# A wait on GpSimd's scaling of queries and keys for VectorE's division of the probabilities two tiles back

## The chip, the cores and the metric

The kernel runs on one core of a Trainium2 chip. Its time is the device time of that core in microseconds (us), the median of three runs. Five engines share the work: TensorE (PE) multiplies, VectorE (DVE), ScalarE (ACT) and GpSimd (POOL) work element by element, and SyncE (SP) issues the transfers. Each engine runs its own instructions in order; between engines only semaphores hold an instruction back.

## The reference

Two macaron halves (a two-layer transformer with local attention and a gated feed-forward, added at half weight) stand around a state-space mixer. The input is 2 x 1024 tokens of 128 features.

```python
def _layer(x, wqkv, qs, ksc, wo, lg, lb, w1, b1, w2, b2):
    h = shift_token(x)
    q, k, v = jnp.split(h @ wqkv, 3, axis=-1)
    q, k, v = (to_heads(q), to_heads(k), to_heads(v))
    q = l2norm(q) * qs
    k = l2norm(k) * ksc
    q, k = rotary_xpos(q, k)
    o = local_attention(q, k, v)      # softmax over a window of 128 keys
    x = x + o.transpose(0, 2, 1, 3).reshape(b, n, INNER) @ wo
    h = layernorm(shift_token(x)) * lg + lb
    a, g = jnp.split(h @ w1 + b1, 2, axis=-1)
    return x + (a * jax.nn.gelu(g, approximate=False)) @ w2 + b2
...
x = x + 0.5 * _L0_ffn_ref(_layernorm(x, axis=-1), ...)    # two such layers
x = x + _L0_attn_ref(_layernorm(x, axis=-1), ...)         # the mixer
x = x + 0.5 * _L0_ffn_ref(_layernorm(x, axis=-1), ...)    # two such layers again
```

## The kernel before, in words

Each macaron half runs 32 tiles of 128 tokens (16 a layer, two layers) through a pipeline that is written out by hand: a loop over steps `k`, in which each engine does its part of several tiles at once. In the names below `i` is the tile of one macaron (0 to 31) and `t` the tile of the whole program (0 to 63); tiles 0 to 31 belong to the first macaron, 32 to 63 to the second. The order on each engine is the order of the code, and semaphores tie the engines together. What the prediction touches, for tile `i`:

- TensorE, step `i`: queries and keys (L475, L478). VectorE then multiplies them by the rotary tables out of PSUM (`rotate`, L879 to L881, six instructions). ScalarE squares the rotated tile's projections (L765, held back until `rotate` has been done), and VectorE sums the squares (L912) and clips them (L920).
- GpSimd, step `i`: `add_halves` (L1036) adds the two products of `rotate`, `inverse_norm` (L1043) raises the sums to the power -0.5, and `scale` (L1051) multiplies the rotated queries and keys by it into `qkn`, one of two buffers.
- TensorE, step `i + 2`: transposes of `qkn` (L498, L505), ScalarE copies them (L751, L757), scores (L520, L531). VectorE takes the row maxima (L890), ScalarE the exponentials with their sums (L800).
- VectorE, start of step `i + 3`: `recip` takes the reciprocal of the sums (L899) and divides the probabilities in two instructions of 128 x 512 (L902), in place in SBUF; the second one raises `s_pn`. Then TensorE transposes the probabilities (L546, L555), ScalarE copies them (L772, behind the squares of the newer tile on its queue), and TensorE makes the context (L575) and one step later the output projection (L592).

On VectorE a step goes: division of tile `k - 3`, rotation of tile `k`, row maximum of tile `k - 2`, sum of squares of tile `k`, small work, and then other work that the step carries. In the first macaron that other work is the building of tables for the mixer (L1161 to L1291); in every fourth step it is the gate of a feed-forward chunk (L438), whose matmuls (L418, L424) TensorE does at that place in both macarons. The variance of a layer norm (L368) comes every fourth step too.

Of the kernel before, what the change touches and what calls it, by code (L numbers as in the profile page):

```python
# [67 lines left out]
def bc(ap, shape):  # L68
    return ap.to_broadcast(list(shape))
# [10 lines left out]
def build(nc, ins, kpad, rotd, out):  # L80
    with ExitStack() as ctx:
# [3 lines left out]
        def sem(name):  # L85
            return ctx.enter_context(nc.semaphore(name))
# [180 lines left out]
        s_pn = sem("s_pn")  # L267
# [71 lines left out]
        def live(i):  # L339
            return 0 <= i < RUN  # L340
# [29 lines left out]
        def norm_pow(pool, n):  # L370
            pool.wait_ge(s_vare, n + 1)
            if n > 3:
                pool.wait_ge(s_rb, n - 3)
            pool.tensor_tensor(rstd[:, n % 4, :], vare[:, n % 4, :], exp_half[:, 0:4], ALU.pow).then_inc(s_rstd, 1)  # L374
# [13 lines left out]
        def inner_norm(m, c):  # L388

            return NORMS * m + CHUNKS + c + (2 if m == 0 and c == LCHUNKS - 1 else 0)  # L390

        def norm_at(m, k):

            if k in (0, 2, 4):
                c = k // 2 + 1
                return NORMS * m + c, c, None
            if k % 4 == 0 and 8 <= k <= 4 * (LCHUNKS + 1):
                c = k // 4 - 2
                return inner_norm(m, c), None, c
            return None  # L400
# [628 lines left out]
        def macaron_pool(pool, m):  # L1029
            t0, n0 = RUN * m, NORMS * m  # L1030

            def add_halves(i):
                t = t0 + i
                pool.wait_ge(s_rq, t + 1)
                pool.wait_ge(s_rk, t + 1)
                pool.tensor_tensor(t1[t % 2], t1[t % 2], t2[t % 2], ALU.add).then_inc(s_add, 1)  # L1036

            def inverse_norm(i):
                t = t0 + i
                pool.wait_ge(s_cl, t + 1)  # L1040
                if t:
                    pool.wait_ge(s_qkn, t)
                pool.tensor_tensor(rn[:, :], smax[:, t % 2, :], exp_half[:, :], ALU.pow).then_inc(s_rn, 1)  # L1043

            def scale(i):
                t = t0 + i
                pool.wait_ge(s_rn, t + 1)
                pool.wait_ge(s_add, t + 1)
                if t > 1:
                    pool.wait_ge(s_tk, t - 1)  # L1050
                pool.tensor_tensor(qkn[t % 2].rearrange("p (h d) -> p h d", d=DH),  # L1051
                                   t1[t % 2].rearrange("p (h d) -> p h d", d=DH),
                                   bc(rn[:, :].unsqueeze(2), (P, 2 * H, DH)), ALU.mult).then_inc(s_qkn, 1)

            norm_pow(pool, n0)
            if m == 0:
                rotary(pool, 1)
            for k in range(STEPS):
                if live(k):
                    add_halves(k)  # L1060
                if norm_at(m, k) is not None:
                    norm_pow(pool, norm_at(m, k)[0])
                if m == 0 and k == 33:
                    norm_pow(pool, MIX_N[0])
                    norm_pow(pool, MIX_N[1])
                if live(k):
                    inverse_norm(k)
                    scale(k)
            norm_pow(pool, inner_norm(m, LCHUNKS - 1))
# [223 lines left out]
        def rotary(eng, l):  # L1293

            eng.wait_ge(s_raw, 48)
            for tab, raw, to, fro in ((rot_a, raw_c, slice(0, DH), slice(0, DH)),
                                      (rot_b, raw_s, slice(0, 32), slice(32, 64)),
                                      (rot_b, raw_s, slice(32, 64), slice(0, 32))):
                last = eng.tensor_tensor(tab[:, l, :, :, to], raw[:, :, :, to],
                                         bc(qks[:, l, :, fro].unsqueeze(1), (P, SEQ_TILES, 2, to.stop - to.start)),  # L1300
                                         ALU.mult)
            last.then_inc(s_rotl[l], 1)
# [544 lines left out]
```

## Time and profile before

| what | value |
|---|---|
| median of three runs | 890.23 us (888.07 to 891.22) |
| profiled execution, its own time | 891.91 us |
| profiled execution, span from first to last instruction | 890.0 us |
| mean granted TensorE clock | 0.982 of full speed |
| busy: PE, DVE, ACT, POOL | 812.6, 625.4, 588.0, 508.5 us |

Durations are taken from the profiled execution alone; its own time is its span and 1.9 us around it. The first macaron ends at about 380 us, the second begins at about 517 us, and the mixer lies between. Busy time of one engine overlaps that of the others; what counts is where an engine that is needed next stands idle.

### The profile page before, as it was taken

Reading aid. Unit: us, or ns where it says so; the run is one execution under the profiler, and the core shown is the slowest. Engines: PE = TensorE matmul, PEld = TensorE weight load, DVE = VectorE, ACT = ScalarE, POOL = GpSimd, SP = SyncE. Lnnn points to the kernel's source line nnn. Section 1 sums busy time; section 2 is a strip of 40 time slices with the busy share of each in tenths; the row PEclk is TensorE's granted clock in tenths of the full one; section 3 lists DMA queues with packets and bytes.
Section 4 is the critical chain, followed back from the end, with each engine's and each line's share of the span. In section 5 each row is a group of like instructions: output and inputs, shape, how many; then the busy total and the mean of one; then the engine's idle time right before and its main releaser. Section 6 shows DMA issues by size and latency. Waiting matters only on the chain. (4 is left out here: it accounts for less than half of the span.)

```text
span 890.0 us, 22946 instructions
## 1 busy us (share of the span) xinstructions
PE 812.6 (91%) x8866; PEld 539.7 (61%) x8866; DVE 625.4 (70%) x1230; ACT 588.0 (66%) x1749; POOL 508.5 (57%) x239
## 2 busy tenths in 40 slices
PE   4789999999999998988878968999999999999986
PEld 2466757566666665754557635766767666666652
DVE  3798969888999988537154357786767767686632
ACT  1467888787878787723531227877878787878750
POOL 4877858585858586102000058886858586766700
PEclk9899999999999999999999979999999999999998
DMA  6233412111111111037386411211211112120210
GB/s 210 61 79 84 144 25 49 36 37 38 37 42 32 38 25 38 13 84 195 105 231 167 167 36 38 48 38 37 49 29 46 36 37 49 24 47 17 49 37 24
DMA packets 55840, 57.31 MB, mean 64 GB/s; under 512 B 5386, under 2 KB 40628, under 8 KB 55348
## 3 DMA queue, kind: packets, MB, share of 16 engines
q1 hardware_dynamic: 55732, 55.84, 24.0%
q8 instruction: 71, 1.16, 0.5%
q14 instruction: 37, 0.30, 0.1%
HBM read 27.25 MB, written 3.41 MB: 34 GB/s over the span
## 5 line engine op out<-in xcount | busy, mean ns | idle before, releaser
L1036 POOL TENSOR_TENSOR arena<-arena 128x1024 f32<-128x1024 f32 x64 | 151.1, 2361 | 145.1 <-DVE arena L881 145.0
L1043 POOL TENSOR_TENSOR rn<-smax,exp_half 128x16 f32<-128x16 f32 x64 | 187.6, 2932 | 20.7 <-DVE smax L920 18.2
L800 ACT ACTIVATE arena<-bank,mx 128x128 f32<-128x128 f32 x512 | 181.2, 407 | 1.0 <-DVE mx L890 1.0
L374 POOL TENSOR_TENSOR rstd<-vare,exp_half 128x4 f32<-128x4 f32 x28 | 29.5, 1054 | 191.9 <-DVE vare L368 191.9
L1051 POOL TENSOR_TENSOR arena<-arena,rn 128x1024 f32<-128x1024 f32 x64 | 129.1, 2018 | 5.0
L800 ACT ACTIVATION_READ_ACCUMULATOR arena<-bank,mx 128x1 f32 x512 | 126.8, 248 | 0.0
L879 DVE TENSOR_TENSOR arena<-bank,arena 128x512 f32<-128x512 f32 x128 | 87.3, 682 | 15.9 <-PE bank L475 15.0
L781 ACT ACTIVATE vk<-bank 128x512 f32<-128x512 f32 x64 | 38.2, 597 | 87.7 <-PE bank L486 87.7
L902 DVE TENSOR_TENSOR arena<-arena,rsum 128x512 f32<-128x512 f32 x128 | 94.2, 777 | 2.2
L890 DVE TENSOR_REDUCE mx<-bank 128x4 f32<-128x512 f32 x128 | 82.1, 682 | 16.9 <-PE bank L531 15.8
L418 PE MATMUL bank<-arena,w 128*128 128x512 f32 (+1 forms) x192 | 90.3, 616 | 2.5 <-DVE xa L385 0.9
L575 PE MATMUL bank<-arena,vk 128*64 128x64 f32 x2048 | 76.5, 227 | 14.1 <-ACT arena L772 7.9
L765 ACT ACTIVATE arena<-bank 128x512 f32<-128x512 f32 x128 | 72.3, 600 | 24.6 <-DVE arena L881 24.3
L575 PEld LDWEIGHTS bank<-arena,vk 128*64 128x64 f32 x2048 | 68.7, 138 | 23.3 <-ACT arena L772 11.1
L912 DVE TENSOR_REDUCE ssum<-arena 128x16 f32<-128x1024 f32 x64 | 77.3, 1208 | 7.2 <-ACT arena L765 6.7
L475 PE MATMUL bank<-arena 128*128 128x512 f32 x128 | 70.9, 637 | 7.7 <-issue 3.9
L438 DVE SCALAR_TENSOR_TENSOR arena<-bank,b1c,arena 128x512 f32<-128x512 f32 (+1 forms) x48 | 34.6, 746 | 58.7 <-ACT arena L431 58.7
L772 ACT ACTIVATE arena<-bank 128x512 f32<-128x512 f32 x128 | 69.8, 604 | 7.7 <-PE bank L546 7.7
L486 PE MATMUL bank<-arena 128*128 128x512 f32 x128 | 67.1, 606 | 5.9 <-ACT arena L751 5.6
L592 PE MATMUL bank<-arena,wo 128*128 128x128 f32 x512 | 69.1, 278 | 1.5 <-ACT arena L789 1.5
L478 PE MATMUL bank<-arena 128*128 128x512 f32 x128 | 69.3, 624 | 0.0
L592 PEld LDWEIGHTS bank<-arena,wo 128*128 128x128 f32 x512 | 63.3, 192 | 8.5 <-issue 6.8
(171 smaller groups left out, 1489.8 us busy)
## 6 DMA issues: line engine op xcount, KB each, us to landing
vk<-vk SPq DMA_DIRECT2D x128, 128.0 KB, 2.3
arena<-kpad SPq DMA_DIRECT2D x32, 512.0 KB, 7.1
arena<-xa SPq DMA_DIRECT2D x32, 128.0 KB, 2.3
arena<-xb SPq DMA_DIRECT2D x32, 128.0 KB, 2.3
arena<-in_wqkv SPq DMA_DIRECT2D x4, 768.0 KB, 4.9
rotd<-arena SPq DMA_DIRECT2D x1, 2048.0 KB, 7.3
arena<-rotd SPq DMA_DIRECT2D x2, 1024.0 KB, 8.9
x_main<-in_x SPq DMA_DIRECT2D x4, 256.0 KB, 4.4
```

The costliest lines, as they stand in the source:

```text
L418: last = pe.matmul(UP[f][g][0:w, :], w1[:, l, g * HID + at:g * HID + at + w], y, start=True, stop=True)
L575: last = pe.matmul(OB[DH * r:DH * (r + 1), j * P + WIN * w:j * P + WIN * (w + 1)], vv[:, h, :], pT[:, r, j, WIN * w:WIN * (w + 1)], start= ...
L592: last = pe.matmul(WO, wo[:, l, j, :], oT[:, j, :], start=(j == 0), stop=(j == 3), skip_group_check=True)
L765: act.activation(sq[t % 2][:, at:at + INNER], bk[:, :], ACT.Square).then_inc(s_to, 1)
L800: last = act.activation(prob[:, r, j, :], SC[r][:, j * P:(j + 1) * P], ACT.Exp, bias=mx[:, 4 * r + j:4 * r + j + 1], accum_out=esum[:, t % ...
L879: dve.tensor_tensor(o1, src, bc(ta.unsqueeze(1), (P, H, DH)), ALU.mult)
L890: last = dve.tensor_reduce(mx[:, 4 * r:4 * r + 4], SC[r][:, :].rearrange("p (h d) -> p h d", d=P), AX.X, ALU.max, negate=True)
L902: last = dve.tensor_tensor(prob[:, r, :, :], prob[:, r, :, :], bc(rsum[:, 4 * r:4 * r + 4].unsqueeze(2), (P, 4, P)), ALU.mult)
L912: dve.tensor_reduce(ssum[:, :], sq[t % 2].rearrange("p (h d) -> p h d", d=DH), AX.X, ALU.add).then_inc(s_ss, 1)
L1036: pool.tensor_tensor(t1[t % 2], t1[t % 2], t2[t % 2], ALU.add).then_inc(s_add, 1)
L1043: pool.tensor_tensor(rn[:, :], smax[:, t % 2, :], exp_half[:, :], ALU.pow).then_inc(s_rn, 1)
L1051: pool.tensor_tensor(qkn[t % 2].rearrange("p (h d) -> p h d", d=DH), t1[t % 2].rearrange("p (h d) -> p h d", d=DH), bc(rn[:, :].unsqueeze( ...
```

## The change

One wait is added in front of GpSimd's scaling of tile `i`: the semaphore `s_pn` must have been raised for tile `i - 2`, that is, VectorE must have written the second half of that tile's divided probabilities. `live(i - 2)` leaves out the first two tiles of each macaron, so 60 of the 64 scalings get the wait. The division of tile `i - 2` stands at the start of step `i + 1` on VectorE; the scaling of tile `i` is the last instruction of step `i` on GpSimd. No instruction is added, taken away or moved on any engine; behind the change the scaling's line is L1053.

```diff
@@ -1046,6 +1046,8 @@
                 t = t0 + i
                 pool.wait_ge(s_rn, t + 1)
                 pool.wait_ge(s_add, t + 1)
+                if live(i - 2):
+                    pool.wait_ge(s_pn, t - 1)
                 if t > 1:
                     pool.wait_ge(s_tk, t - 1)
                 pool.tensor_tensor(qkn[t % 2].rearrange("p (h d) -> p h d", d=DH),
```

## Rows read from the trace of the kernel before

**Rows 1.** The page, busy us of each engine (share) xinstructions

```profile
PE 812.6 (91%) x8866; PEld 539.7 (61%) x8866; DVE 625.4 (70%) x1230; ACT 588.0 (66%) x1749; POOL 508.5 (57%) x239
```

**Rows 2.** Windows: stretch, length; busy of PE, PEld, DVE, ACT, POOL; clock, DMA

```profile
171.71:214.39 42.68, 41.28 (x423) 27.26 (x422) 36.54 (x76) 33.44 (x104) 29.87 (x13) 1.00 0.16 37
...
661.53:703.19 41.66, 41.51 (x432) 27.70 (x429) 30.85 (x62) 33.70 (x104) 30.10 (x14) 1.00 0.17 39
```

**Rows 3.** Waits of PE, 170 to 352, then 566 to 838: total, times, longest

```profile
PE bank L575 <- ACT arena L772: 5.5, 5, 1.3
...
PE bank L575 <- issue: 1.0, 2, 0.5
```

**Rows 4.** L902 in 15 to 375, in 520 to 890; L1051: ns min/median/max

```profile
L902 DVE TENSOR_TENSOR arena<-arena,rsum 128x512 f32<-128x512 f32 x64 | 52.8, 866 | 1.1
...
L902 DVE TENSOR_TENSOR arena<-arena,rsum 128x512 f32<-128x512 f32 x64 | 41.4, 688 | 1.1
...
L1051 POOL TENSOR_TENSOR arena<-arena,rn x64: 1901/1907/2466, 30.3 to 839.0; 128x1024 f32<-128x1024 f32 x64
```

**Rows 5.** Timeline (start us, us taken), DVE and POOL, tile 18 and tile 47

```profile
214.42 3.00 DVE L902 TENSOR_TENSOR arena<-arena,rsum 128x512 f32<-128x512 f32 x2
...
214.73 2.15 POOL L1051 TENSOR_TENSOR arena<-arena,rn 128x1024 f32<-128x1024 f32 x1
...
671.39 1.29 DVE L902 TENSOR_TENSOR arena<-arena,rsum 128x512 f32<-128x512 f32 x2
...
672.38 2.06 POOL L1051 TENSOR_TENSOR arena<-arena,rn 128x1024 f32<-128x1024 f32 x1
```

**Rows 6.** Timeline of ACT and PE behind the division at 214.42; brackets: idle before, releaser

```profile
220.47 1.08 ACT L772 ACTIVATE arena<-bank 128x512 f32<-128x512 f32 x2
...
221.65 1.17 PE L575 MATMUL bank<-arena,vk 128*64 128x64 f32 x32 [0.89 <-ACT arena L772]
222.75 0.66 PE L498 MATMUL bank<-consts,arena 128*128 128x128 f32 x4
```

**Rows 7.** Timeline of POOL, DVE and PE around the scaling of tile 17

```profile
201.03 1.90 POOL L1051 TENSOR_TENSOR arena<-arena,rn 128x1024 f32<-128x1024 f32 x1
...
205.31 1.29 DVE L902 TENSOR_TENSOR arena<-arena,rsum 128x512 f32<-128x512 f32 x2
...
209.27 2.36 POOL L1036 TENSOR_TENSOR arena<-arena 128x1024 f32<-128x1024 f32 x1 [6.33 <-DVE arena L881]
...
213.96 0.66 PE L498 MATMUL bank<-consts,arena 128*128 128x128 f32 x4
```

**Rows 8.** Line L879, ns min/median/max, and one of it in the timeline

```profile
L879 DVE TENSOR_TENSOR arena<-bank,arena x128: 671/681/693, 19.6 to 831.7; 128x512 f32<-128x512 f32 x128
...
672.60 0.68 DVE L879 TENSOR_TENSOR arena<-bank,arena 128x512 f32<-128x512 f32 x1
```

**Rows 9.** Timeline of DVE and PE in the fifth step of the first macaron

```profile
55.56 2.76 DVE L902 TENSOR_TENSOR arena<-arena,rsum 128x512 f32<-128x512 f32 x2
...
63.29 0.15 DVE L368 TENSOR_SCALAR vare<-bank 128x4 f32<-128x4 f32 x1
...
58.38 0.66 PE L546 MATMUL bank<-consts,arena 128*128 128x128 f32 x4 [0.48 <-DVE arena L902]
...
63.59 2.00 PE L575 MATMUL bank<-arena,vk 128*64 128x64 f32 x32 [2.33 <-DVE vare L368]
```

**Rows 10.** Windows as in rows 2, and a PE wait that ends where the second begins

```profile
63.50:70.20 6.70, 6.61 (x44) 4.75 (x45) 4.94 (x9) 3.54 (x14) 5.80 (x3) 0.53 0.06 17
...
549.20:556.00 6.80, 6.66 (x76) 3.97 (x80) 5.09 (x12) 5.71 (x22) 5.60 (x3) 1.00 0.18 41
...
549.19 1.17 PE L575 MATMUL bank<-arena,vk 128*64 128x64 f32 x32 [1.89 <-ACT arena L772]
```

**Rows 11.** Timeline of DVE behind the stretch of low clock: its two waits for PE

```profile
69.30 0.69 DVE L879 TENSOR_TENSOR arena<-bank,arena 128x512 f32<-128x512 f32 x1 [1.66 <-PE bank L475]
...
73.02 1.29 DVE L890 TENSOR_REDUCE mx<-bank 128x4 f32<-128x512 f32 x2 [0.51 <-PE bank L531]
```

## The prediction

> **What bounds the kernel now.** I read the page first: TensorE is busy for 812.6 of 890.0 us [rows 1], so a wait of another engine counts only where TensorE then stands still. Second, the windows of one period of four tiles (one of them carries a feed-forward chunk): 42.68 us in the first macaron, 41.66 in the second, though TensorE is busy for the same 41.3 to 41.5 us in both [rows 2]. The first macaron has about 1 us a period in which TensorE waits. Third, the waits of TensorE over tiles 13 to 30 of the first macaron: one line only, five waits of the context matmuls (L575) for ScalarE's copies of the transposed probabilities (L772), 5.5 us together, the longest 1.3 [rows 3]. By the timeline they are 1.24, 0.89, 0.89, 1.25 and 1.24 us (sum 5.51). The second macaron has no wait for L772 in its corresponding tiles; its two of 0.5 us there lie in its first steps [rows 3], where the first macaron has them too.
>
> Fourth, what makes those copies late. VectorE's divisions (L902, two per tile) cost 52.8 us in the first macaron and 41.4 in the second, for the same 64 instructions [rows 4]. The 11.4 us sit in seven pairs: the first at 55.56 (tile 1's, beside the scaling of tile 3) takes 2.76 us [rows 9], the six beside the scalings of tiles 10, 14, 18, 22, 26 and 30 take 2.85 to 3.00; the one at tile 18 takes 3.00 and a plain pair 1.29 [rows 5]. In each of the seven GpSimd's scaling (L1051) is running: at 214.73 the scaling starts, 0.31 us after the pair of divisions; the second division ends at 217.42, 0.54 after the scaling does [rows 5]. The other order is there too: at 671.39 the divisions start, at 672.38 the scaling, and now the scaling is the longer one, 2.06 instead of 1.90 us, which is the 0.16 us by which it met the end of the divisions (minimum 1901 ns, maximum 2466) [rows 4, 5]. The two exclude each other, and whoever comes first makes the other wait.
>
> From there the chain is: division, rotation of queries and keys (L879 to L881), ScalarE's squares, which wait for the rotation, and behind them on ScalarE's queue the copies L772. At tile 18 the copies run from 220.47 for 1.08 us, and TensorE, out of work since 220.76, begins the context at 221.65, after 0.89 us idle [rows 6].
>
> **The change.** One wait on 60 of the 64 scalings: all but the first two of each macaron wait until the division of the tile two back has been done. No instruction is added, removed or reordered. Where both are ready together the division now always goes first.
>
> *What it removes.* The seven stretched divisions become pairs of 1.29 us. VectorE gets back 1.47 us in the first (2.76 less 1.29) and 1.56 to 1.71 in the six others, 11.4 in all. Of this only what TensorE waited for shortens the run. Five of the six: each wait of 0.89 to 1.25 us is shorter than the 1.56 to 1.71 that the division comes forward, and the second macaron, the same work on TensorE without a stretched division, has no such wait. I count all 5.51 us. The sixth (tile 10, at 128.7 us) has no TensorE wait behind it, so 0. The seventh lies in the first steps, where VectorE is the bound: it is busy without a pause from its division at 55.56 to beyond the variance at 63.29, and for that variance (L368) TensorE waits 2.33 us, to 63.59 [rows 9]. All of this comes 1.47 us earlier: TensorE starts at 62.12, and I count 1.47. Sum so far 6.98 us.
>
> *The clock.* After that wait of 2.33 us the granted clock of 63.50 to 70.20 us is 0.53, so nearly all of it at 1.2 GHz, TensorE running 6.61 of 6.70 us [rows 10]. TensorE then keeps VectorE waiting twice, 1.66 us before a rotation and 0.51 before a row maximum [rows 11], 2.17 together. The changed kernel waits less here: TensorE's work before the wait moves by 0.48 (its own wait for the stretched division [rows 9]), the end of the wait by 1.47, so 2.33 becomes 1.34. What does the clock do after 1.34? Bounds: nothing returned (0), or both of VectorE's waits (2.17). The nearest row is the same step of the second macaron: a wait of 1.89 us, and 549.20 to 556.00 at clock 1.00 [rows 10]. I take 2.17 as the likelier for this execution, and keep 0 for the range.
>
> *What it adds.* The scaling starts later, by 0.1 to 0.6 us in most tiles, 2.5 to 3.2 in the seven, and 5.57 where a feed-forward chunk holds VectorE's division back: at tile 17 the scaling ran from 201.03, and the divisions only from 205.31 to 206.60 [rows 7]. Behind it on GpSimd stands the sum of the halves of the next tile (L1036); it waits for the rotation, which on VectorE follows that very division and takes 2.5 us, while the scaling takes 1.90. At tile 17 the sum starts at 209.27 after 6.33 us idle [rows 7]; the scaling moved to about 206.75 ends near 208.65. So the sum isn't delayed, and neither is the power behind it (L1043). The consumer is TensorE's transposes (L498): at tile 17 they start at 213.96 [rows 7], 5.3 us after the new end; at tile 18 at 222.75 [rows 6], where the scaling, behind a division that now ends at 215.71, is done by 217.8, 4.1 us ahead even of transposes that come 0.89 earlier. Of the 60 tiles this one has the least cover: from the scaling's end at 216.88 to 222.75 are 5.87 us, less the 2.69 from its old start to the stretched division's end leaves 3.2. I cost the wait at nothing; its cover is those 3.2 us or more, and an overrun would cost the overrun itself, per tile.
>
> *The new neighbours.* The scaling now lies beside the rotations every time. Is that a new collision? They overlap in most tiles already: at 672.60 a rotation runs in 0.68 us beside the scaling of 672.38 [rows 5, 8]. All 128 of L879 took 671 to 693 ns [rows 8]. So no cost. What the rotations have that the divisions haven't is an operand in PSUM.
>
> [...]
>
> **Sum.** The profiled execution took 891.91 us (span 890.0, 1.9 around it). 891.91 - 6.98 - 2.17 = 882.8; with no clock returned 884.9. The profiled one is 1.68 us above the median of the three timed runs (890.23; they spread over 888.07 to 891.22, about the size of one such slow stretch). If the median run didn't have the slow stretch, 890.23 - 6.98 = 883.2. Both readings meet near 883.0, which I predict.
>
> **The rivals.**
> *A second wait right behind (not much faster).* Take the division away and L575 could meet another wait: the second copy also needs the second group of transposes, and ScalarE's exponentials fill the rest of its queue. For it: in the first macaron VectorE has table work that the second lacks (36.54 against 30.85 us busy in a period [rows 2]). Against it: that leaves 6 us free in a period. If half of the 6.98 comes back as such waits and the clock returns nothing: 891.91 - 3.5 = 888.4, or 886.7 against the median.
> *Nothing that can be told.* TensorE's waits are covered by something that I took for a follower, so that VectorE only idles 11.4 us more: 890. Against it is the second macaron's period.
> *Slower.* The scaling takes the rotations' place as the partner in the lock: if it held them up, VectorE would lose up to 1.90 us in each of 60 tiles, and by the five waits (0.89 to 1.25 us of TensorE for 1.56 to 1.71 of VectorE) about 1 us a tile, 60 us in all, so about 940. It decides from 7 tiles on. Rows 8 speak plainly against it.
> *GpSimd's chain becomes the tighter one (slower as well).* GpSimd is busy 30.10 us in a period of four tiles [rows 2], 7.5 a tile. It decides once a late scaling overruns its cover of 3.2 us; by 0.5 us in each of 60 tiles it would cost 30 us, 913 after the 9.15 gained. Against it: 11.6 us of the 41.66 are idle on it [rows 2], and its sum of halves waits for the rotation anyway [rows 7]. [...]
>
> **How the numbers follow.** Forecast (stalls gone, waits returned, clock or not): 0.78, time 880 to 885.5. Half returned: 0.10, 885.5 to 888.4. Nothing: 0.08. The two slower rivals together: 0.04. A change of 0.3%, 2.7 us, is about what a measurement of this kernel can tell from none, so faster means under 887.5: all of the first and most of the second, 0.87; same 0.09; slower 0.04. The range reaches down to 880.0 (the 9.15 us of both terms from 889.15, midway between the lowest timed run and the median) and up to 887.0, into the half returned.
>
> **What would show it.** Right: no division L902 over 0.75 us (64 in 41.4 us in the first macaron too); five waits of L575 for L772 gone; scalings beside a division, of 2.06 us and more, gone; periods of 41.7 us in the first macaron. The granted clock behind the wait that was at 63.59 tells the last term. Wrong: a wait of L498 for L1053, rotations above 0.7 us, or periods that stay at 42.7 with a new releaser of L575.

## The result and the profile after

The changed kernel takes 883.27 us in the median of five runs (879.67 to 884.88), the kernel before 891.04 in five (888.07 to 894.88): ratio 0.9901, 95% interval 0.9877 to 0.9925, so 8.8 us or 1.0% faster by the ratio (6.7 to 11.0 by its interval; the two medians lie 7.8 us apart). Gains in timed runs are worked out from the ratios in the same way below. The forecast was 883.0, faster. The profiled execution took 883.27 us, its span 881.3.

From the page, the busy time of the engines and two of the costliest groups (busy us, mean ns, then the idle time before them and its releaser):

```profile
PE 810.2 (92%) x8866; PEld 538.0 (61%) x8866; DVE 614.4 (70%) x1230; ACT 587.6 (67%) x1749; POOL 501.3 (57%) x239
...
L1053 POOL TENSOR_TENSOR arena<-arena,rn 128x1024 f32<-128x1024 f32 x64 | 121.9, 1905 | 99.1 <-DVE arena L902 96.5
...
L902 DVE TENSOR_TENSOR arena<-arena,rsum 128x512 f32<-128x512 f32 x128 | 82.8, 688 | 2.2
```

VectorE is busy for 11.0 us less (625.4 before [rows 1]). The divisions now take 82.8 us in both macarons together, where they took 52.8 and 41.4 [rows 4]; GpSimd's scaling now waits 96.5 us for them, and costs nothing by it. The two lines by themselves, minimum, median and maximum in ns:

```profile
L902 DVE TENSOR_TENSOR arena<-arena,rsum x128: 682/689/694, 45.8 to 847.2; 128x512 f32<-128x512 f32 x128
...
L1053 POOL TENSOR_TENSOR arena<-arena,rn x64: 1901/1905/1909, 31.0 to 832.2; 128x1024 f32<-128x1024 f32 x64
...
L879 DVE TENSOR_TENSOR arena<-bank,arena x128: 676/681/692, 20.3 to 824.3; 128x512 f32<-128x512 f32 x128
```

No division and no scaling is stretched any more, on either side of the exclusion; the rotations run as before [rows 8], though 58 of the 60 scalings now lie beside one (the last of each macaron has no rotation behind its division).

The scaling of tile 18 in the timeline of DVE, POOL and PE, which answers to [rows 5, 6]:

```profile
209.65 1.29 DVE L902 TENSOR_TENSOR arena<-arena,rsum 128x512 f32<-128x512 f32 x2
211.25 0.69 DVE L879 TENSOR_TENSOR arena<-bank,arena 128x512 f32<-128x512 f32 x1 [0.31 <-PE bank L475]
...
211.17 1.90 POOL L1053 TENSOR_TENSOR arena<-arena,rn 128x1024 f32<-128x1024 f32 x1 [1.30 <-DVE arena L902]
214.00 2.36 POOL L1036 TENSOR_TENSOR arena<-arena 128x1024 f32<-128x1024 f32 x1 [0.93 <-DVE arena L881]
...
214.93 1.06 PE L592 MATMUL bank<-arena,wo 128*128 128x128 f32 x8
215.91 1.20 PE L575 MATMUL bank<-arena,vk 128*64 128x64 f32 x32
217.04 0.66 PE L498 MATMUL bank<-consts,arena 128*128 128x128 f32 x4
```

The pair takes 1.29 us, the scaling starts 0.23 us after its end and lies beside the rotation, and the context matmuls follow the output projection without a wait (0.89 us before). The transposes come 3.97 us after the scaling's end. The waits of PE over the same tiles, 163 to 345 us, and then in the fifth step:

```profile
PE bank L486 <- ACT arena L751: 1.5, 1, 1.5
...
PE bank L575 <- DVE vare L368: 1.4, 1, 1.4
```

The five waits of [rows 3] are gone (the first row lies at 344.75, behind them; the kernel before waits there too). The wait of 2.33 us [rows 9] is now 1.4. Windows, columns as in rows 2: behind that wait, and a period of each macaron:

```profile
62.70:69.70 7.00, 6.91 (x91) 4.86 (x92) 6.90 (x14) 4.61 (x17) 5.99 (x4) 1.00 0.24 74
168.30:209.60 41.30, 41.15 (x423) 27.34 (x422) 34.99 (x77) 33.35 (x104) 29.67 (x13) 1.00 0.16 38
654.17:695.83 41.66, 41.51 (x432) 27.70 (x429) 30.85 (x62) 33.70 (x104) 29.70 (x14) 1.00 0.17 39
```

The clock behind the wait is 1.00 where it was 0.53 [rows 10], and TensorE idles 0.15 us in this period of the first macaron instead of 1.4 [rows 2].

Where the 8.7 us of span went, by the starts of TensorE's transposes (L498) in both traces, each from the timeline:

| from the transposes of tile | before | after | difference |
|---|---|---|---|
| span's start to tile 0 | 32.30 | 32.99 | +0.69 |
| tile 0 to tile 5 (first steps) | 52.06 | 48.22 | -3.84 |
| tile 5 to tile 9 | 44.69 | 44.67 | -0.02 |
| tile 9 to tile 31 (rest of first macaron) | 233.87 | 227.76 | -6.11 |
| tile 31 to tile 32 (the mixer between) | 168.24 | 170.31 | +2.07 |
| tile 32 to tile 63 (second macaron) | 314.67 | 314.52 | -0.15 |
| tile 63 to the end | 44.16 | 42.88 | -1.28 |

### The profile page after: what moved, and what is told of

It reads as the page before. It is cut to its first block and busy times, and to the rows that moved or that the text cites. A ratio compares the mean times of both kernels' runs of the same rounds, so it can differ in the third digit from the quotient of the medians.

```text
span 881.3 us, 23006 instructions
## 1 busy us (share of the span) xinstructions
PE 810.2 (92%) x8866; PEld 538.0 (61%) x8866; DVE 614.4 (70%) x1230; ACT 587.6 (67%) x1749; POOL 501.3 (57%) x239
## 5 line engine op out<-in xcount | busy, mean ns | idle before, releaser
L1053 POOL TENSOR_TENSOR arena<-arena,rn 128x1024 f32<-128x1024 f32 x64 | 121.9, 1905 | 99.1 <-DVE arena L902 96.5
L879 DVE TENSOR_TENSOR arena<-bank,arena 128x512 f32<-128x512 f32 x128 | 87.3, 682 | 15.4 <-PE bank L475 14.6
L902 DVE TENSOR_TENSOR arena<-arena,rsum 128x512 f32<-128x512 f32 x128 | 82.8, 688 | 2.2
L772 ACT ACTIVATE arena<-bank 128x512 f32<-128x512 f32 x128 | 69.8, 604 | 8.4 <-PE bank L546 8.2
```

The costliest lines, as they stand in the source:

```text
L879: dve.tensor_tensor(o1, src, bc(ta.unsqueeze(1), (P, H, DH)), ALU.mult)
L902: last = dve.tensor_tensor(prob[:, r, :, :], prob[:, r, :, :], bc(rsum[:, 4 * r:4 * r + 4].unsqueeze(2), (P, 4, P)), ALU.mult)
```

## The experiments

All ratios are against runs of the kernel before on the same chip; stretches are read from one profiled execution each.

**The same wait, one tile older.**

```diff
+                if live(i - 3):
+                    pool.wait_ge(s_pn, t - 2)
```

> The same wait on the same scalings, but for the division of the tile three back, which has been done before the scaling is ready. Theory A (the order of the two decides: a scaling that runs first holds a division up): nothing changes, within 1.5 us of the kernel before; the seven stretched pairs of divisions (2.76 to 3.00 us) and the five TensorE waits for L772 (0.89 to 1.25 us) stay. Rival B (any extra wait on GpSimd, or its later dispatch, loosens something else): most of the 8 us gained comes here too.

Measured: 893.06 us, ratio 1.0005 (0.9982 to 1.0028). Line L902 in ns (min, median, max) and the PE waits in the fifth step:

```profile
L902 DVE TENSOR_TENSOR arena<-arena,rsum x128: 677/691/2399, 45.4 to 856.9; 128x512 f32<-128x512 f32 x128
...
PE bank L575 <- DVE vare L368: 2.3, 1, 2.3
```

All seven stretched pairs are still there. A wait on GpSimd as such changes nothing; that it is for the division two tiles back does.

**The wait on tile 3 alone.**

```diff
+                if t == 3:
+                    pool.wait_ge(s_pn, t - 1)
```

> The wait on one scaling alone, that of tile 3. Theory A: the division at 55.6 us falls from 2.76 to 1.29 us, the TensorE wait for the variance from 2.33 to 1.4 us, the clock behind it stays at 2.4 GHz; the first tiles gain 1.47 + 2.17 = 3.6 us, up to 4.4; the six other stretched pairs stay. About 4 us faster than before in the timed runs, if these had the slow stretch, 1.5 if not. Rival (the clock comes back for another reason): 1.5 us in the trace too.

Measured: 890.04 us, ratio 0.9976 (0.9955 to 0.9997), so 2.1 us (0.3 to 4.0). In the trace the wait is 1.4 us, the clock behind it 1.00 and the stretch from tile 0 to tile 5 takes 48.27 us: 3.8 less than before. The timed gain lies between the 1.47 of the division alone and the 3.64 with the clock, but its interval reaches from near nothing to beyond both, so it doesn't show the clock's share.

**The wait on the six tiles alone.**

```diff
+                if t in (10, 14, 18, 22, 26, 30):
+                    pool.wait_ge(s_pn, t - 1)
```

> The wait on six scalings alone, those of tiles 10, 14, 18, 22, 26 and 30. Theory A: the five TensorE waits for L772 go, 5.5 to 5.8 us in the trace between tiles 9 and 31; the pair of 2.76 us at 55.6 us and the slow clock behind it stay. Rival (a second wait takes their place): 2 to 3 us only.

Measured: 884.65 us, ratio 0.9929 (0.9906 to 0.9952), so 6.3 us (4.3 to 8.4). Tile 9 to tile 31 takes 227.57 us, 6.3 less than before, and the five waits are gone. With the 2.1 us of tile 3 that makes 8.4 of the 8.8: within these intervals, seven waits out of sixty carry the change.

**The wait filled.**

```diff
+                if m == 0 and k == 4:
+                    pe.wait_ge(s_sqq, 5)
+                    for _ in range(16):
+                        pe.matmul(QB[:, 0:P], ident, ident, start=True, stop=True,
+                                  skip_group_check=True)
                 if live(k - 3):
                     context(k - 3, k)
```

> The kernel before, with 16 matmuls of 128 columns put into TensorE's wait of 2.33 us at 61.3 us (their result goes to a bank that the next queries overwrite); all divisions as before. It adds work and changes no result. Clock theory: TensorE is no longer idle there for over 0.7 us, the granted clock of the next 7 us stays at 2.4 GHz, and the two VectorE waits of 1.66 and 0.51 us go: about 2.2 us less up to tile 5, with the division at 55.6 us still 2.76 us. Rival (the slow stretch isn't due to that wait, or costs nothing): no gain, or a loss of up to 1 us.

Measured: 893.09 us, ratio 1.0017 (1.0002 to 1.0032). Timeline of PE at the fill (L687), and a window that begins within it:

```profile
62.00 3.74 PE L687 MATMUL bank<-consts 128*128 128x128 f32 x32
65.67 1.20 PE L575 MATMUL bank<-arena,vk 128*64 128x64 f32 x32
...
64.00:70.70 6.70, 6.70 (x66) 4.88 (x64) 6.26 (x14) 3.83 (x16) 6.07 (x4) 1.00 0.10 28
```

The fill was twice as long as I meant (each float32 matmul is two records, 3.74 us in all), so the context starts 1.2 us later than before when both are counted from tile 0's transposes (32.48 against 31.29). Still tile 5 is reached after 50.36 us against 52.06, with all divisions stretched. In the trace the clock theory holds: without the idle time the granted clock is 1.00, also from 65.6 to 72.3 us, behind the fill, and that is worth 1.7 us net against this trace of the kernel before. Against the traces in which the same wait was followed by 0.75 instead of 0.53 (the six tiles, 50.54 us, and the second macaron, 50.64) it is worth only 0.2 to 0.3, and this trace has the slower of two tails (44.28 us; see the sum below). The timed runs show no gain and rather a loss of 1.5 (0.2 to 2.9), and their mean granted clock is that of the kernel before (0.982 against 0.983); why they lose stays open.

**The opposite order.**

```diff
                 dve.wait_ge(s_exp, t + 1)
+                if live(i + 2):
+                    dve.wait_ge(s_qkn, t + 3)
```

> The opposite order: VectorE's division of a tile waits for GpSimd's scaling of the tile two ahead, in 60 tiles, so that the scaling always goes first. Theory A with the swap rule: VectorE is the side that can't afford to wait; three tiles in four (all but those behind a feed-forward chunk) push the division back by 2 to 4 us, TensorE waits 1 us or more in each: 30 to 100 us slower than before. Rival (the order is indifferent as long as the two don't meet): within 8 us of the changed kernel, since no division is stretched here either.

Measured: 1026.4 us, ratio 1.1513 (1.1463 to 1.1564): 134.5 us slower, beyond the upper bound. The three largest waits of PE:

```profile
PE bank L575 <- ACT arena L772: 55.0, 30, 2.2
PE bank L575 <- DVE vare L368: 29.3, 14, 2.3
PE bank L546 <- DVE arena L904: 24.9, 25, 3.7
```

No division is stretched here either (682 to 694 ns). That the two don't meet is not enough; VectorE must be the one that goes first. With these waits the mean granted clock falls to 0.941 from 0.982, and TensorE is busy for 854.0 us instead of 812.6, so the 134.5 us hold some time of the clock as well as the waits. The waits for L772, five of 5.5 us together in tiles 13 to 30 before [rows 3], are thirty of 55 us over the whole program.

**The scaling behind the rotation.**

```diff
+                if live(i - 2):
+                    pool.wait_ge(s_pn, t - 1)
+                if live(i - 2) and live(i + 1):
+                    pool.wait_ge(s_rk, t + 2)
```

> The changed kernel with a later scaling still: it also waits for the rotation that follows the division on VectorE, 2.5 us more in 58 tiles. Theory A (the scaling has at least 3.2 us of cover ahead of TensorE's transposes): about 0.7 us of cover is left in the tightest tiles, the sum of halves behind it starts 1.9 us later and is needed later still; the same time as the changed kernel, within 2 us, no TensorE wait for the scaling in the loop. Rival (GpSimd's chain is nearly as tight as VectorE's): 10 us or more slower than the changed kernel.

Measured: 942.85 us, ratio 1.0569 (1.0525 to 1.0613): 60 us slower than the changed kernel. My expectation failed. Two PE waits, then line L920 (VectorE's clip), then POOL and DVE in the timeline:

```profile
PE bank L575 <- DVE vare L368: 19.8, 14, 4.3
PE bank L575 <- DVE xa L444: 17.7, 11, 1.6
...
L920 DVE TENSOR_SCALAR smax<-ssum x64: 174/1774/2159, 26.9 to 888.2; 128x16 f32<-128x16 f32 x64
...
695.11 1.90 POOL L1055 TENSOR_TENSOR arena<-arena,rn 128x1024 f32<-128x1024 f32 x1 [7.27 <-DVE arena L881]
696.97 2.35 POOL L1036 TENSOR_TENSOR arena<-arena 128x1024 f32<-128x1024 f32 x1
...
697.21 2.13 DVE L920 TENSOR_SCALAR smax<-ssum 128x16 f32<-128x16 f32 x1
```

TensorE does not wait for the scaling in the loop, as expected. But the sum of halves starts 1.9 us later, directly behind the scaling, and now runs when VectorE comes to the clip: the clip, 0.17 us long, is held from 697.21 until the sum has ended at 699.32. From 60 to 870 us the fifty-eight clips of this kernel take 90.8 us; all 64 of the kernel before take 14.8. Each of the sixty that are held ends 0.02 to 0.04 us after the sum beside it. It is the same exclusion with another pair.

**The second macaron alone.**

```diff
+                if m == 1 and live(i - 2):
+                    pool.wait_ge(s_pn, t - 1)
```

> The wait in the second macaron alone, where no division is stretched. Theory A: no change, within 1.5 us of the kernel before; all seven stretched pairs and the slow clock behind the fifth step of the first macaron stay. Rival B (a part of the gain comes from the later scaling itself): a gain of 2 us or more, in the second macaron's 314.5 us.

Measured: 890.92 us, ratio 0.9998 (0.9977 to 1.0018). The second macaron takes 314.43 us (314.67 before). Where nothing is stretched, the wait buys nothing.

**A fill in place of six scalings.**

```diff
+                if t in (10, 14, 18, 22, 26, 30):
+                    pool.memset(qkn[t % 2], 0.0).then_inc(s_qkn, 1)
+                    return
```

> The kernel before with the scaling of tiles 10, 14, 18, 22, 26 and 30 replaced by a fill of the same 128 x 1024 buffer with zeros (these six tiles' queries and keys are left unscaled and zero, so the attention there isn't the reference's). The fill reads nothing from SBUF and takes about 0.95 us alone. If the exclusion is a matter of what GpSimd reads (the Trainium skill's rule): the six divisions take 1.29 us a pair, and the five TensorE waits for L772 go. If anything GpSimd does in SBUF holds a division up: pairs of 1.6 to 2.2 us.

Measured, in one run: 886.0 us. Timeline of DVE and POOL at tile 18:

```profile
213.18 1.29 DVE L902 TENSOR_TENSOR arena<-arena,rsum 128x512 f32<-128x512 f32 x2
...
213.47 0.95 POOL L1052 MEMSET arena<- 128x1024 f32 x1
```

The fill writes as many elements beside the divisions, and neither is stretched; tile 9 to tile 31 takes 227.80 us. So GpSimd's writing is not what excludes. By the Trainium skill ("SBUF — State Buffer", "Who interferes with whom") it is its reading, and the trace agrees. The fill is also half as long, but it lies wholly within the divisions.

**The late scaling with another clip**, the kernel of 942.85 us with the clip as a reduction over two columns:

```diff
-        ssum = sb("ssum", [P, 2 * H])
+        ssum = sb("ssum", [P, 2 * H, 2])
...
-                dve.tensor_scalar(smax[:, t % 2, :], ssum[:, :], 1e-24, None, ALU.max).then_inc(s_cl, 1)
+                dve.tensor_reduce(smax[:, t % 2, :], ssum[:, :, :], AX.X, ALU.max).then_inc(s_cl, 1)
...
+            pool.memset(ssum[:, :, :], 1e-24).then_inc(s_init, 1)
```

> The kernel with the scaling behind the rotation (942.9 us), but with VectorE's clip of the sums of squares (a maximum with 1e-24) written as a reduction over two columns, the second of which holds 1e-24: the same values, another kind of instruction. Theory C (the 60 us were the exclusion again: the sum of halves, 1.9 us later, now meets the clip, and VectorE waits for it): the rotations ran unharmed beside GpSimd, and so do the reductions; the clip falls from 1.57 to about 0.2 us on average, and the time comes back to within 15 us of the changed kernel's 883. Rival D (GpSimd's chain itself is too late): no change, 935 us or more.

Measured: 896.31 us, ratio 1.0044 (1.0026 to 1.0063): 46.5 of the 60 us come back. The clip's line, and what is left, in the first macaron, POOL and DVE:

```profile
L920 DVE TENSOR_REDUCE smax<-ssum x64: 185/186/188, 26.2 to 841.6; 128x16 f32<-128x32 f32 x64
...
309.70 2.36 POOL L1036 TENSOR_TENSOR arena<-arena 128x1024 f32<-128x1024 f32 x1
...
310.24 2.90 DVE L1292 TENSOR_TENSOR arena<-arena 128x1024 f32<-128x1024 f32 x1
```

The second macaron is back at 314.48 us, to the tenth that of the changed kernel (314.52), with the scaling 2.5 us later in it: its cover ahead of the transposes was real. What is left lies in the first macaron: 3.5 us from tile 0 to tile 5, 3.7 to tile 9 and 4.8 to tile 31 (232.59 us) more than in the changed kernel. There the late sum meets the table work, 2.90 instead of 1.24 us; no run takes that away by itself, so this part is argued.

**The changed kernel with the other clip, and the changed kernel again**, on one chip. The first has the diff above on top of the change.

> The changed kernel with the same rewritten clip. Theory C: the two clips of 1.7 to 2.0 us (second tile of each macaron) and the one of 0.47 us fall to 0.2; TensorE has next to no wait behind them, so 0 to 2 us faster than the changed kernel, about 882. Rival (the reduction is dearer than the maximum): slower by 64 times a few tenths, of which TensorE sees little: within 2 us.

> The changed kernel once more, on the same chip as the two beside it: 0.990 of the kernel before, no stretched division, and in the trace the wait of about 1.4 us in the fifth step with the clock at 2.4 GHz behind it. A slow clock behind that wait here would say that 1.4 us is not safely short.

Measured: 881.80 us, 0.9883 (0.9856 to 0.9909), and 882.61 us, 0.9891 (0.9867 to 0.9915). The changed kernel repeats its result; the other clip isn't told apart from it. In the traces the fifth step's wait is 1.46 and 1.42 us; the window behind it in the second:

```profile
62.90:70.00 7.10, 6.86 (x91) 4.81 (x92) 7.00 (x16) 4.69 (x18) 5.94 (x4) 1.00 0.26 70
```

## Why the prediction was right, step by step

- *The divisions were held up by the scaling, and the order removes it:* shown. Seven stretched pairs became none; the wait for an older tile leaves them; the fill that doesn't read leaves no stretch either. One reading was loose: the scaling at 672.38 lies beside the end of the divisions for 0.30 us and is 0.16 us longer; the prediction took the two for the same [rows 5].
- *Five TensorE waits, 5.51 us:* 6.11 us from tile 9 to tile 31 in the changed kernel, 6.30 with the six waits alone. Some 0.6 us more than the waits I added up: 0.23 of it lies between tiles 9 and 13, where tile 10 was counted at nothing (41.88 before, 41.65 after). The rest is open.
- *The first steps, 1.47 for the division and 2.17 for the clock:* 3.84 us from tile 0 to tile 5, against 3.64. The clock term, which the prediction could only bound, came out at its upper end in the profile, and that is partly luck. The granted clock was 1.00 after a wait of 1.4 to 1.5 us in the four traces that have it (the changed kernel twice, the one with the other clip, tile 3 alone). After 2.3 us in the same step it was 0.53 or 0.54 in three (before, the older wait, the fill of zeros) and 0.75 or 0.76 in three (the six tiles, the second macaron, the late scaling with the other clip). In the six tiles alone, where it was 0.75, the stretch from tile 0 to tile 5 took 50.54 us, so the term is then about 0.85 us, not 2.17 (50.54 - 48.22 - 1.47). The trace that the prediction was made from happened to have the larger fall. Nor was the row that it went by enough: behind the 1.89 us of the second macaron the clock was 1.00, but in the same trace it was 0.52 behind a wait of 1.94 us in the tail, shown below. In timed runs tile 3 alone gave 2.1 us of the 3.64, with an interval that holds both.
- *The wait itself costs nothing:* right in its result. The step on cover was wrong, though. I named the 3.2 us ahead of the transposes, and said that an overrun would cost itself. 2.5 us of lateness cost 60 us without using up that cover: the narrow place was the sum of halves ending just as VectorE comes to the clip. Of the new neighbours the prediction looked at the rotations alone, and not at what the rest of GpSimd's queue would meet. The clip has one SBUF input. The Trainium skill ("SBUF — State Buffer", "Who interferes with whom") says that a VectorE instruction with at most one SBUF input doesn't meet GpSimd outside the modes with two ports, and names `tensor_scalar`, which the clip is, among those that can enter them. The trace agrees in that the clip is held, 2.13 us; which mode it ran in no trace shows. Nor was 3.2 us the least cover: tile 2's scaling ends 2.64 us ahead of its transposes in both traces.

  In the changed kernel's fifth step the sum runs from 60.19 to 62.55, and the clip from 62.40 to 62.58. Three of its clips are held, at 33.27 (1.96 us), 524.53 (1.71) and 569.82. The kernel before had two, so the trace behind the prediction already showed the hold. Timeline of POOL and DVE, first the kernel before, then the changed kernel:

```profile
32.16 2.35 POOL L1036 TENSOR_TENSOR arena<-arena 128x1024 f32<-128x1024 f32 x1
...
32.60 1.94 DVE L920 TENSOR_SCALAR smax<-ssum 128x16 f32<-128x16 f32 x1
...
567.90 2.37 POOL L1036 TENSOR_TENSOR arena<-arena 128x1024 f32<-128x1024 f32 x1 [0.82 <-DVE arena L881]
...
569.82 0.47 DVE L920 TENSOR_SCALAR smax<-ssum 128x16 f32<-128x16 f32 x1
```

- *No instruction is added:* the trace counts 60 more (23006 against 22946), as many as there are new waits. In the second macaron, where nothing was stretched, they cost nothing that can be seen.
- *The sum:* 9.15 us were worked out against the profiled execution's own time, 8.64 came (891.91 to 883.27). Two stretches that the change doesn't touch moved by more than the difference: the mixer took 2.07 us longer, the tail 1.28 less. In the mixer the granted clock of 431 to 471 us is 0.96, where the kernel before shows 1.00 in its own (440 to 480). The eleven experiments, none of which touches the mixer, take 169.4 to 172.3 us for it, so the 168.24 of the kernel before was the shortest of all. The tail's 1.28 us go with the clock: behind a wait of TensorE of 1.94 or 1.95 us (L379) the window of 6.7 us, columns as in rows 2, is at 0.52 in the kernel before and at 0.75 in the changed one.

```profile
871.70:878.40 6.70, 5.83 (x10) 2.56 (x11) 1.00 (x2) 0.69 (x1) 0.03 (x1) 0.52 0.06 24
...
864.30:871.00 6.70, 5.80 (x12) 2.50 (x13) 1.44 (x2) 0.69 (x1) 0.07 (x1) 0.75 0.07 27
```

  All thirteen traces have that wait, four of them with 0.52 to 0.55 behind it and tails of 43.7 to 44.3 us, nine with 0.75 and 42.6 to 43.0. So the mechanism of the gain is shown, but that 883.27 lies 0.3 us from 883.0 is partly luck: the mixer's 2.07 us and the tail's 1.28, which are not the change's, happened to go opposite ways, and the clock's part of the first steps could as well have been 0.85.
- *The rivals:* no second wait stood behind the five. The rotations were not held up. GpSimd's chain did not become the tighter one, and turned out to be dear through the clip rather than through the transposes.

## What to carry to other kernels

When one engine's instruction is now and then several times as long as its brothers, look at what GpSimd does in the same microseconds: here 11.4 us of VectorE hung on which of the two came first, and one wait on GpSimd, which costs TensorE nothing, turned it around. Give the first turn to the engine whose successor is on the path; the other order cost 134 us here. Moving GpSimd's work later moves everything that is queued behind it too, so check each of VectorE's instructions that the whole queue will now meet, not only the consumer of the one that was moved.

## What the runs showed of the hardware

- The opening says that between engines only semaphores hold an instruction back. The divisions (a pair at 3.00 instead of 1.29 us), the scalings (2.06 instead of 1.90 at tile 47) and the clips were held without a semaphore between the two.
- A VectorE clip of 16 columns (0.17 us) took 2.13 us beside a GpSimd sum of 1024 columns, though it has only one SBUF input. As a reduction with the same result all 64 took 0.19 us, 59 of them beside the same sum.
- GpSimd's fill of 128 x 1024, which reads nothing, ran in 0.95 us beside the divisions without either of them growing.
- In one step the clock fell behind TensorE's wait of 2.3 us in six traces of six, by two amounts (0.53 or 0.54, and 0.75 or 0.76, over the next 6.7 to 6.8 us), and in none of four behind 1.4 to 1.5 us. The length of the wait alone doesn't say what follows: behind 1.94 us in the tail it fell in thirteen of thirteen, behind 2.26 us at the start of the mixer in six of thirteen (0.75 or 0.76; 1.00 in the others), and behind 1.89 or 1.90 us in the second macaron's fifth step in none of the twelve that have it. What decides it stays open.
